# Sharing the row sums of a two-layer graph kernel among VectorE, GpSimd and DMA, with fewer chunks multiplied natively

## The diff under test

- Row sums: VectorE adds planes 0 and 1 of each chunk (and plane 2 in blocks 0 to 3) onto accumulators that now lie in PSUM. GpSimd adds plane 3, from block 4 on without its first eighth (448 of 512 columns), onto `acc_plane` in SBUF. From block 4 on, plane 2 and that eighth of plane 3 are read a second time from DRAM by DMAs of GpSimd's queue that accumulate in SBUF, in two alternating accumulators; a last accumulating DMA merges the two, and VectorE adds the result to `total` at position 3 of the next block.
- Native chunks in pass one: chunk 14 in all blocks and chunks 1 to 9 while b <= k, 74 instead of 164. The weights that mix the order are changed.
- EARLY is 9 instead of 10: chunk 9 of layer two, in blocks 10 to 19, is multiplied in pass two and no longer in pass one. Pass two has 265 chunks instead of 255.
- One `part_ps` bank instead of two; the row sums' matmuls move to position 4 of the next block; layer two's constants, `part` and `x_in` are loaded at other places; the first chunk comes in four transfers; eight matmuls on the identity precede the first chunk; the tail's stacked matmul takes all 128 rows.

```diff
-EARLY = 10
+EARLY = 9
 RAW, SPLIT = 5, 2
 EPS = 1e-5
-
-
-STAY_NATIVE = (11, 13, 14, 16, 17, 18)
+WARM = 8
+DMA_SUMS = 4
+
+
+STAY_NATIVE = (14,)
 
 
 def is_native(b, k):
-    return k in STAY_NATIVE or (1 <= k <= 8 and b <= k)
+    return k in STAY_NATIVE or (1 <= k <= 9 and b <= k)
...
-        if singles and lead >= 0 and len(order) > 1:
+        if singles and (lead >= 0 and len(order) > 1 or not order and not natives):
             order.append(singles.pop(0))
-            lead -= 2.3
-        elif due(doubles, d) > due(natives, n):
+            lead -= 1.8
+        elif due(doubles, d) > due(natives, n) and order:
             order.append(doubles.pop(0))
-            lead += 0.5
+            lead += 0.9
...
+def dma_sums(b):
+    return b >= DMA_SUMS
+
+
+def shared(b):
+
+    n = min(R, N - b * R)
+    return n // 8 if dma_sums(b) else 0
+
+
+def planes_in_psum(b):
+    return 2 if dma_sums(b) else 3
+
+
+def fetched(pos):
+    return min(NB, max(0, pos - 3) * NB // (NB - 4))
...
-    acc = sb("acc", [128, C * R])
+    acc_plane = sb("acc_plane", [128, R])
+    part = acc_plane
+    acc_dma = [sb("acc_dma0", [128, R + R // 8]), sb("acc_dma1", [128, R + R // 8])]
...
-    part_ps = [ps("part_ps0"), ps("part_ps1")]
-    nat, h0_ps, sums_ps = ps("nat"), ps("h0_ps"), ps("sums_ps")
+    part_ps, nat, h0_ps = ps("part_ps"), ps("nat"), ps("h0_ps")
+    sums_ps = h0_ps
+    acc = nc.alloc_psum_tensor("acc", [128, 3, R], f32)
...
                         sp.wait_ge(a_lo_ready, old.s + 1)
                     if old.p == 1:
                         sp.wait_ge(summed, old.g + 1)
+                        if not old.tail and old.pos >= 2:
+                            sp.wait_ge(plane_summed, old.planes)
...
                 src = adj[st.b, st.k] if st.b < NB - 1 else adj_last[st.k]
+                if st.g == 0:
+                    for t in range(C):
+                        sp.dma_start(raw[:, 0, t * R:(t + 1) * R], src[:, t * R:(t + 1) * R]).then_inc(first_tile[t], 16)
+                    return
...
+            def sum_plane(st):
+
+                if st.pos < 2 or st.tail:
+                    return
+                n, q = st.cols, shared(st.b)
+                plane = acc_plane[:, 0:n - q]
+                if st.native:
+                    pool.wait_ge(raw_loaded[st.slot], 16 * st.loads)
+                    pool.wait_ge(summed, st.g)
+                else:
+                    pool.wait_ge(a_lo_ready, st.s + 1)
+                if st.pos == 2 or st.planes == planes_before(st.b) + 1:
+                    pool.wait_ge(plane_begun, st.b + 1)
+                else:
+                    pool.wait_ge(plane_summed, st.planes - 1)
+                nc.gpsimd.tensor_tensor(plane, plane, raw[:, st.slot, 3 * n + q:4 * n], ALU.add).then_inc(plane_summed, 1)
+
+            def sum_from_dram(b, i):
+
+                step, n, q, side = STEPS[b * NB + i], min(R, N - b * R), shared(b), i % 2
+                width = n if step.tail else n + q
+                before = (b - DMA_SUMS) * NB // 2 + i // 2
+                src = (adj[b, step.k] if b < NB - 1 else adj_last[step.k])[:, 2 * n:2 * n + width]
+                if i < 2:
+                    if b > DMA_SUMS:
+                        pool.wait_ge(rows_summed, b)
+                    pool.dma_start(acc_dma[side][:, 0:width], src).then_inc(dma_summed[side], 16)
+                else:
+                    pool.wait_ge(dma_summed[side], 16 * before)
+                    pool.dma_start(acc_dma[side][:, 0:width], src, accum_op=ALU.add).then_inc(dma_summed[side], 16)
+
+            def merge_from_dram(b):
+
+                width = min(R, N - b * R) + shared(b)
+                for side in range(2):
+                    pool.wait_ge(dma_summed[side], 16 * (b - DMA_SUMS + 1) * NB // 2)
+                pool.dma_start(acc_dma[0][:, 0:width], acc_dma[1][:, 0:width], accum_op=ALU.add).then_inc(dma_merged, 16)
+
+            for st in STEPS:
+                if st.p == 1:
+                    sum_plane(st)
+                    if dma_sums(st.b):
+                        for i in range(fetched(st.pos), fetched(st.pos + 1)):
+                            sum_from_dram(st.b, i)
+                if 1 <= st.turn <= NB and st.pos == 1 and dma_sums(st.turn - 1):
+                    merge_from_dram(st.turn - 1)
...
+            def load_part(b):
+                cols = min(R, N - b * R)
+                act.wait_ge(part_stored, 16 * (NB - 1))
+                act.wait_ge(s_ready, NB + b)
+                act.wait_ge(rows_summed, NB)
+                act.dma_start(part[:, 0:cols], part_dram[b, :, 0:cols]).then_inc(part_loaded, 16)
...
-                here, n = acc[:, 0:st.summed], st.cols
+                n, q, some = st.cols, shared(st.b), planes_in_psum(st.b)
+                here = acc[:, 0:some, 0:n]
+
+                def planes_of(o):
+                    return raw[:, o.slot, 0:some * n].rearrange("p (t n) -> p t n", t=some)
+
                 if st.pos == 0:
                     return
                 dve.wait_ge(raw_loaded[st.slot], 16 * st.loads)
                 if st.pos == 1:
                     first = STEPS[st.g - 1]
-                    dve.wait_ge(raw_loaded[first.slot], 16 * first.loads)
-                    if st.b:
+                    if first.g:
+                        dve.wait_ge(raw_loaded[first.slot], 16 * first.loads)
+                    else:
+                        for t in range(C):
+                            dve.wait_ge(first_tile[t], 16)
+                    if st.b and dma_sums(st.b - 1):
+                        dve.wait_ge(folded, 2 * st.b)
+                    elif st.b:
                         dve.wait_ge(rows_summed, st.b)
-                    nc.vector.tensor_tensor(here, raw[:, first.slot, 0:st.summed], raw[:, st.slot, 0:st.summed],
-                                            ALU.add).then_inc(summed, 2)
+                    nc.vector.tensor_tensor(acc_plane[:, 0:n - q], raw[:, first.slot, 3 * n + q:4 * n],
+                                            raw[:, st.slot, 3 * n + q:4 * n], ALU.add).then_inc(plane_begun, 1)
+                    nc.vector.tensor_tensor(here, planes_of(first), planes_of(st), ALU.add).then_inc(summed, 2)
                     return
                 dve.wait_ge(summed, st.g)
-                nc.vector.tensor_tensor(here, here, raw[:, st.slot, 0:st.summed], ALU.add).then_inc(summed, 1)
+                nc.vector.tensor_tensor(here, here, planes_of(st), ALU.add).then_inc(summed, 1)
                 if st.pos == NB - 1:
                     dve.wait_ge(summed, st.g + 1)
-                    nc.vector.tensor_tensor(acc[:, 0:2 * n], acc[:, 0:2 * n], acc[:, 2 * n:4 * n],
-                                            ALU.add).then_inc(folded, 1)
-                    dve.wait_ge(folded, st.b + 1)
+                    dve.wait_ge(plane_summed, st.planes)
                     dve.wait_ge(h0_turned, st.b + 1)
-                    nc.vector.tensor_tensor(total[:, 0:n], acc[:, 0:n], acc[:, n:2 * n],
-                                            ALU.add).then_inc(rows_summed, 1)
+                    if q:
+                        nc.vector.tensor_copy(total[:, 0:q], acc[:, 0, 0:q]).then_inc(share_copied, 1)
+                    nc.vector.tensor_tensor(total[:, q:n], acc[:, 0, q:n], acc_plane[:, 0:n - q], ALU.add).then_inc(folded, 1)
+                    dve.wait_ge(folded, 2 * st.b + 1)
+                    if q:
+                        dve.wait_ge(share_copied, st.b - DMA_SUMS + 1)
+                    nc.vector.tensor_tensor(total[:, 0:n], acc[:, 1, 0:n], total[:, 0:n], ALU.add).then_inc(folded, 1)
+                    if some == 3:
+                        dve.wait_ge(folded, 2 * st.b + 2)
+                        nc.vector.tensor_tensor(total[:, 0:n], acc[:, 2, 0:n], total[:, 0:n],
+                                                ALU.add).then_inc(rows_summed, 1)
+
+            def add_from_dram(b):
+
+                n, q = min(R, N - b * R), shared(b)
+                dve.wait_ge(folded, 2 * b + 2)
+                dve.wait_ge(dma_merged, 16 * (b - DMA_SUMS + 1))
+                link(nc.vector.tensor_tensor(total[:, 0:n], total[:, 0:n], acc_dma[0][:, 0:n], ALU.add))
+                nc.vector.tensor_tensor(total[:, 0:q], total[:, 0:q], acc_dma[0][:, n:n + q],
+                                        ALU.add).then_inc(rows_summed, 1)
...
+                if 1 <= st.turn <= NB and st.pos == 3 and dma_sums(st.turn - 1):
+                    add_from_dram(st.turn - 1)
...
             def tail1(n, pos):
-                if pos == 1:
+                if pos == 4:
                     pe.wait_ge(rows_summed, n + 1)
-                    if n:
-                        pe.wait_ge(nat_read, n)
+                    pe.wait_ge(h0_t_ready, n + 1)
                     for c in range(C):
                         last = nc.tensor.matmul(sums_ps[:, c:c + 1], total[:, c * P:(c + 1) * P], ones[:],
```

(87 more changed lines are left out.)

16 lines of the change are left out of this document (4 added, 12 removed).

## The computation

```python
# h = relu(layernorm(x)); layer one
x = x + relu(adj @ (items @ Wi.T + bi) + h @ Wu.T + bu)
# layer two
h = relu(layernorm(x))
d = adj.sum(axis=1) ** -0.5          # 0 where infinite
x = x + ((d[:, None] * adj * d[None, :]) @ h) @ W.T + b
```

## The kernel as it stood

| | before |
|---|---|
| median of 3 runs | 2339.48 us (2339.34 to 2344.67) |
| profiled execution: time, span | 2347.48 us, 2345.6 us |
| TensorE matmul busy (PE) | 2310.3 us, 98% |
| VectorE busy (DVE) | 2114.4 us, 90% |
| ScalarE busy (ACT) | 1055.2 us, 45% |
| GpSimd busy (POOL) | 0.9 us |
| mean DMA rate | 305 GB/s |

### Profiler output for the unedited kernel

One profiled execution on the slowest core, in us unless ns is written; L12 is line 12 of the kernel. 1 busy time (PEld: TensorE's weight loads), 2 busy tenths in 40 slices (PEclk: granted clock), 3 DMA queues, 4 the chain that ended last, 5 costly groups with the idle time before them and its releaser, 6 DMA issues.

```text
span 2345.6 us, 24529 instructions
## 1 busy us (share of the span) xinstructions
PE 2310.3 (98%) x9464; PEld 1704.2 (73%) x9464; DVE 2114.4 (90%) x1761; ACT 1055.2 (45%) x847; POOL 0.9 (0%) x8
## 2 busy tenths in 40 slices
PE   8999999999999999999999999999999999999999
PEld 4565566666777777777777777788788888877787
DVE  7999999999999999899899899888988888887788
ACT  2233332333343343243243243245767667666565
POOL 0000000000000000000000000000000000000000
PEclk9999999999999999999999999999999999999999
DMA  9888877776676676676676676668999999999998
GB/s 395 330 305 315 306 273 290 283 282 260 261 279 241 259 260 241 248 265 240 247 265 240 248 264 239 248 217 300 372 396 396 413 396 401 406 377 370 358 395 307
DMA packets 117764, 714.80 MB, mean 305 GB/s; under 512 B 13072, under 2 KB 14096, under 8 KB 37648
## 3 DMA queue, kind: packets, MB, share of 16 engines
q1 hardware_dynamic: 98496, 679.72, 75.8%
q10 hardware_dynamic: 19152, 33.53, 3.9%
HBM read 695.45 MB, written 17.74 MB: 304 GB/s over the span
## 4 chain that ended last, share of the span: by engine, by line
PE 87%; DVE 5%; DMA 4%; ACT 2%; issue 1%; SPq 0%; ACTq 0%; DVEq 0%
PE s_ps L597 21%; PE s_ps L614 16%; PE s_ps L605 15%; PE s_ps L607 15%; PE part_ps L607 5%; PE part_ps L605 5%; PE part_ps L614 5%; DVE a_lo L436 3%; DMA raw<-adj 2%; ACT a_hi L281 2%; DMA feat_f<-items 1%; DVE acc L455 1%; PE nat L656 1%; PE nat L638 1%; PE nat L636 1%
## 5 line engine op out<-in xcount | busy, mean ns | idle before, releaser
L281 ACT ACTIVATE a_hi<-raw 128x2048 fp32r<-128x2048 f32 (+1 forms) x491 | 918.7, 1877 | 850.5 <-PE part_ps L607 262.1
L436 DVE TENSOR_TENSOR a_lo<-raw,a_hi 128x2048 fp32r<-128x2048 f32 (+2 forms) x491 | 1054.8, 2155 | 167.4 <-ACT a_hi L281 163.5
L455 DVE TENSOR_TENSOR acc<-acc,raw 128x2048 f32<-128x2048 f32 (+1 forms) x360 | 794.8, 2208 | 12.0 <-DVE acc L455 0.9
L605 PE MATMUL s_ps<-a_hi,feat 128*128 128x512 f32 (+1 forms) x1884 | 774.0, 412 | 1.4 <-ACT a_hi L281 1.4
L607 PE MATMUL s_ps<-a_hi,feat 128*128 128x512 f32 (+1 forms) x1884 | 727.4, 387 | 0.0
L597 PE MATMUL s_ps<-raw,feat_f 128*128 128x512 f32 (+1 forms) x1312 | 576.2, 587 | 6.5 <-DMA raw<-adj 6.5
L614 PE MATMUL s_ps<-a_lo,feat 128*128 128x512 f32 (+1 forms) x1884 | 507.2, 389 | 23.1 <-DVE a_lo L436 22.1
L597 PEld LDWEIGHTS s_ps<-raw,feat_f 128*128 128x128 f32 x1312 | 248.0, 190 | 263.6 <-issue 253.7
L614 PEld LDWEIGHTS s_ps<-a_lo,feat 128*128 128x128 f32 x1884 | 346.9, 189 | 109.6 <-DVE a_lo L436 41.6
L605 PEld LDWEIGHTS s_ps<-a_hi,feat 128*128 128x128 f32 x1884 | 357.3, 190 | 93.4 <-issue 24.5
L607 PEld LDWEIGHTS s_ps<-a_hi,feat 128*128 128x128 f32 x1884 | 357.4, 190 | 89.8 <-issue 23.4
(11 more groups left out here) (62 smaller groups left out, 622.0 us busy)
## 6 DMA issues: line engine op xcount, KB each, us to landing
raw<-adj SPq DMA_DIRECT2D x625, 1024.0 KB, 6.8
raw<-adj_last SPq DMA_DIRECT2D x30, 544.0 KB, 3.9
x_and_d<-x1d ACTq DMA_DIRECT2D x20, 258.0 KB, 5.0
x_in<-x_and_d ACTq DMA_DIRECT2D x20, 258.0 KB, 10.2
feat_f<-items SPq DMA_DIRECT2D x20, 256.0 KB, 9.7
x_in<-xs ACTq DMA_DIRECT2D x20, 256.0 KB, 2.8
out<-res ACTq DMA_DIRECT2D x20, 256.0 KB, 7.4
part_of_second<-part ACTq DMA_DIRECT2D x18, 256.0 KB, 2.3
```

Of the source, the lines that this page charges most:

```text
L281: nc.scalar.activation(a_hi[:, st.s % SPLIT, 0:st.width], raw[:, st.slot, 0:st.width], ACT.Copy).then_inc(a_hi_ready, 1)
L436: nc.vector.tensor_tensor(a_lo[:, st.s % SPLIT, 0:width], raw[:, st.slot, 0:width], a_hi[:, st.s % SPLIT, 0:width].bitcast(f32), ALU.subtr ...
L455: nc.vector.tensor_tensor(here, here, raw[:, st.slot, 0:st.summed], ALU.add).then_inc(summed, 1)
L605: nc.tensor.matmul(out_, feat[lo][:, t], high[:, t * n:t * n + n], start=opens and t == 0, stop=False)
```

## Timing with the edit

Run time went up by 7.8%.

The changed kernel takes 2524.77 us (median of 4 runs, 2513.08 to 2527.03) beside 2339.41 us for the kernel before on the same chip: a ratio of 1.0778, 95% interval 1.0740 to 1.0815. It is slower by 7.8%. The profiled execution has a span of 2524.0 us.

A forecast was written before the change was run, and what follows sets the result against it. The prediction took TensorE to bound pass one, and TensorE and DMA to be near their limits in pass two. From 2339 us it took 72 saved and added 13 of losses, giving 2280 us, range 2255 to 2325.

The forecast's parts named there:

- TensorE bounds pass one: Pass one: TensorE busy 300.00 of 300 us at full clock, VectorE 275.95 us, DMA share 0.68.
- 90 chunks that are split and not native save 72 us: TensorE's path: a native chunk takes 3.51 us, a split single 2.69; each conversion saves 0.82 us, together about 72.
- the 13 of losses that were reckoned with: VectorE, DMA and TensorE all near their limits: 10 to 15 us lost in pass one, a few in pass two.
- a forecast of 86 and 80: Block length from the tenth block on: some 86 us before the change, about 80 us needed after it.
- Chunk 9 moves 26 us from pass one to pass two: TensorE's work on chunk 9: 26 us only changes passes, with no saving in the total.
- VectorE's sums halve and it stays just below TensorE: VectorE, per block: twenty sums shrink from 2.287 to about 1.225 us, five splits add 11.4; busy some 72 of 80 us.
- GpSimd's adds run beside VectorE's sums: Pass one blocks: GpSimd's adds were claimed to run alongside VectorE's sums; no separate cost was given.
- the strongest way to a slower kernel: GpSimd's adds and VectorE's splits delay each other 1 us a chunk: 92 us blocks, 2430 us; chance of any slowdown 0.14.
- DMA fits unless an accumulate costs twice its bytes: DMA, per block: accumulating adds 5.9 MB to 21 MB, 340 GB/s over 80 us against 403 seen, so it fits.

## Afterwards

### Why the prediction was wrong

The main cause of the slowdown from 2339.41 to 2524.77 us is the second reading of part of the matrix by accumulating DMAs. With those DMAs alone left out, and all the rest of the change in place, the kernel took 2285.12 us; so they cost 240 us. The runs split that: 140 us because they accumulate (the same transfers made to overwrite took 2385.78 us with the merging DMA and 2337.39 us without it, against 2524.77 and 2478.74 us), 46 to 48 us for the merging DMA at the end of each block, and 52 us for the plain second reading with its waits.

The steps of the prediction in turn:

- *TensorE bounds pass one, and 90 chunks that are split and not native save 72 us.* Right in mechanism. With the DMA sums left out the kernel gained 56.6 us over the 2341.73 us of the kernel before in the same comparison; 72 less the 13 of losses that were reckoned with is 59. Blocks from the eleventh on fell from 88.0 us to 82.4 us, against a forecast of 86 and 80. That the totals meet so closely is in part luck, as the next step shows.
- *Chunk 9 moves 26 us from pass one to pass two.* In its parts this missed: with it the forecast for pass one is 72 + 26 - 13 = 85 us less. Without the DMA sums pass one ended 69.8 us earlier (1552.0 us for 1621.8), and pass two, with ten chunks more, grew by only 8.3 us (732.1 for 723.8). The two misses, 15 and 18 us, have opposite signs; no run shows why either came about.
- *VectorE's sums halve and it stays just below TensorE.* Right: a sum took 1224 ns against the 1225 read off the old fold, and VectorE was busy for 268.44 of 300 us without the DMA sums, 89%, against the 72 of 80 us forecast.
- *GpSimd's adds run beside VectorE's sums; the strongest way to a slower kernel is that they and the splits hold each other up by 1 us a chunk.* The adds did run beside the sums (an add from 1303.78 us beside VectorE's PSUM sum from 1303.61). The mutual hold was small on average: splits took 2287 ns before and 2303 ns with GpSimd adding but without the DMAs, which is 0.3 us in a block of 18 splits. So the slower kernel that the prediction allowed for, at 2430 us, had another cause than the one that came. The Trainium skill, "SBUF — State Buffer", section "SBUF: two separate sides", says that a VectorE operation with two SBUF inputs and a GpSimd operation that reads SBUF exclude each other for a whole instruction. The trace agrees where the two do meet: one GpSimd add that began at 1321.35 us, beside a split that had begun at 1320.84, took 2.78 us instead of 1.15, and a split that began at 1316.64 us, beside an add that had begun at 1316.15, took 3.14 us instead of 2.28.
- *"DMA fits unless an accumulate costs twice its bytes."* This step failed. It was priced by bytes, 340 GB/s against 403 seen, and its own condition came true: the DMA engines spent 5.57 us for each MB on the accumulating queue against 2.60 us on the raw chunks', and 3.21 us when the same transfers overwrote. The DMA share between 1200 and 1500 us rose from 0.68 to 0.97 at only 295 GB/s. At those prices a block needs 5.9 x 5.57 + 21 x 2.60 = 87 us of all sixteen engines, more than the 80 it was to last; the sum put nothing there and the range ended at 2325 us. The 87 us is an estimate and no proven floor, as busy time can hold waiting too.
- *Left out altogether: the waits.* An accumulating DMA may start only when the one before it in its accumulator has landed (7.9 us in the median, up to 14.0), and the accumulators are free again only when VectorE has added the merged result. That loop, ten links in each of two accumulators, one merge and one add, turned in 96.9 us where the same block lasted 82.4 us without the DMAs. Its waits were readable in the diff, their length was not. With four accumulators instead of two, in a kernel otherwise the same but for 32 DMAs that then overwrite (some 16 us, an estimate), the time fell from 2494.30 to 2411.95 us.

How the late sums reached TensorE can be followed in the waits of the changed kernel: GpSimd idle for 488 us until an accumulating DMA had landed, so its last plane came late (VectorE idle for 100 us at the fold) and the merge later still (71 us); VectorE's splits waited behind these, and TensorE's idle time until a split was ready rose from 22.1 to 127.6 us over the run. With four accumulators instead of two VectorE's idle time at the fold fell from 97 to 19 us (300 to 1700 us). Taking away only GpSimd's adds and the waits for them did not help, 2541.76 us: VectorE then waited 216 us for the merge.

What stays open is how much of the 140 us is engine time, how much the later landing and how much the longer issue that go with it, and why a DMA lands so late under load; the overwriting ones alone would need only 5.9 x 3.21 + 21 x 2.60 = 74 us of the engines in a block, and yet the kernel with them and the merge was 100 us slower than without. From block 11 on, two and four accumulators gave the same blocks of about 89 us at a DMA share of 0.97 to 0.99, which speaks for occupied engines there; in blocks 4 to 10 the doubled accumulators won 68 of the 82 us, which speaks for the waits. Nor was the clock's part separated. From 300 us to the end of pass one the mean granted clock was 0.92 to 0.95 in the changed kernel, a mix of the 2.4 GHz and the 1.2 GHz level, and 1.00 with the DMA sums left out. It fell after TensorE had idled: of the 15 us from 1340 us on it was busy for 8.3, and the granted clock was 0.67 in the last five of them, 0.65 in the next five and 1.00 again from 1360 us. Of the 228 us that pass one lost by the DMA sums, 139 are idle time of TensorE and 89 are longer busy time for the same matmuls (1550.02 us against 1461.04), so the lower clock can account for up to 89 us; since it fell after idle stretches, it would itself be a consequence of the waits.

### What to carry to other kernels

Price a DMA that accumulates by its engine time and not by its bytes: here it took 2.1 times the engine time of a plain chunk load for each MB, and 1.7 times that of the same DMAs overwriting. Then draw the loop that its waits make, number of links times landing time under load plus what frees the accumulator, and compare it with the stage that it is to hide behind; here 96.9 us against the 82.4 us of a block without the DMAs. More accumulators loosen it only while the DMA engines have time left. Work that is moved off a busy engine is free only if its last piece arrives before that engine asks for the result, and an engine that works through its program in order, such as GpSimd here, hands every wait on to its next task.

### What the runs showed of the hardware

- The 288 DMAs that accumulate each needed 66 packets more than the same ones overwriting: (46272 - 27264)/288. Cutting their columns to a quarter left the packets at 46272, and landing took 5.6 us against 7.9, while the queue's engine time fell from 533 to 219 us.
- Issuing one accumulating DMA kept GpSimd for 897 ns, a plain one of the same shape for 550 ns.
- In the changed kernel the accumulating DMAs from DRAM landed after 3.1 us at the least, 7.9 in the median and 14.0 at the most; the thirty plain first ones of blocks 4 to 18 after 4.8, 6.8 and 7.5 us; the merges, which accumulate from SBUF to SBUF, after 3.4, 3.7 and 6.7 us. The Trainium skill, "DMA: Bandwidth & Descriptors", section "Anatomy of one DMA — SWDGE (gpsimd) path", gives a fit of 2.0 us plus the bytes at 436 GB/s, which makes an estimate of 2.7 us for 288 KB. The trace does not agree under the load of the raw chunks: the fastest of those thirty took 4.8 us, and their median of 6.8 us is 2.5 times the estimate.
- The DMA share is not a measure of bytes: between 377 and 1033 us it read 0.96 at 293 GB/s with two accumulators and 0.99 at 320 GB/s with four.
- A sum with its accumulator in PSUM took VectorE 1224 ns for 1024 columns, as long as the 1225 ns of an add of 1024 columns wholly in SBUF.
